# New engine orders, an earlier gather in the expert phase, and a first tap split off for every second pair only

### Which function is being tuned?

```python
xn = _layernorm(x)
# attention: three projections, a causal convolution of 4 taps, silu, a recurrence over time
c = conv_general_dilated((xn @ W_qkv.T), conv_w, depthwise, 4 taps);  q, k, v = split(silu(c))
S = S * exp(g_t);  S = S + k_t (v_t * beta_t);  o_t = q_t S        # 16 heads of 32
s = (o * rsqrt(mean(o * o)) * silu(z)) @ W_out.T
# experts: 8, capacity 1024 tokens each; tokens beyond it keep their own row
h = gelu(xs[expert's tokens] @ W1[e] + b1[e])                       # 512 -> 2048
y = h @ W2[e] + b2[e]                                               # 2048 -> 512
x = x + s * silu(where(kept, y, xs))
```

### Which lines change?

Three things change. The lists in `ORDER` are arranged anew, for all five engines. The first tap goes by ScalarE and GpSimd only for the pairs 0, 2 and 4; for 1, 3 and 5 VectorE adds it, as two more steps of the kind that it uses for the middle taps. In the expert phase GpSimd gathers the next pass's rows before it stores those of the pass before, with the row numbers copied to a buffer of their own (`tok_out`); the products and sums of the routed rows move from GpSimd to VectorE, spread over steps 2 to 7 of the next pass, and the rows of the tokens without a place are handled in steps 7 to 12, where they were spread over steps 3 to 14.

```diff
     "PE": [
-        ("kT", 0), ("z", 0), ("z", 1), ("xT", 0), ("sc", 0), ("vT", 0), ("gates", 0), ("unit", 0), ("logits", 0), ("out", "prev"), ("route", 0),
-        ("unit", 1), ("kT", 1), ("U", 0), ("unit", 2), ("PV", 0), ("vT", 1), ("inter", 0), ("unit", 3), ("decays", 0), ("sc", 1), ("unit", 4),
+        ("kT", 0), ("z", 0), ("z", 1), ("xT", 0), ("sc", 0), ("vT", 0), ("gates", 0), ("unit", 0), ("logits", 0), ("unit", 1), ("route", 0),
+        ("out", "prev"), ("U", 0), ("kT", 1), ("unit", 2), ("PV", 0), ("inter", 0), ("vT", 1), ("unit", 3), ("unit", 4), ("decays", 0), ("sc", 1),
         ("U", 1), ("unit", 5), ("PV", 1), ("out", 0), ("inter", 1),
...
     "DVE": [
-        ("rms", "prev"), ("stats", 0), ("xn", 0), ("k_sum", 0), ("og", "prev"), ("xT", 0), ("vscale", 0), ("D", 0), ("vp", 0), ("oLo", "prev"),
-        ("kw", 0), ("P", 0), ("logits", 0), ("D", 1), ("softplus", 0), ("route", 0), ("k_sum", 1), ("Sscan", 0), ("kw", 1), ("vscale", 1),
-        ("e_split", 0), ("conv", 0), ("factor", 0), ("vp", 1), ("rms", 0), ("conv", 1), ("og", 0), ("conv", 2), ("cumT", 0), ("P", 1), ("oLo", 0),
-        ("conv", 3), ("Sscan", 1), ("squares", 0), ("conv", 4), ("conv", 5),
+        ("rms", "prev"), ("stats", 0), ("xn", 0), ("og", "prev"), ("k_sum", 0), ("vscale", 0), ("xT", 0), ("vp", 0), ("D", 0), ("oLo", "prev"),
+        ("D", 1), ("kw", 0), ("logits", 0), ("P", 0), ("route", 0), ("softplus", 0), ("Sscan", 0), ("k_sum", 1), ("conv", 0), ("vscale", 1),
+        ("conv", 1), ("vp", 1), ("rms", 0), ("e_split", 0), ("factor", 0), ("conv", 2), ("og", 0), ("kw", 1), ("cumT", 0), ("P", 1), ("conv", 3),
+        ("oLo", 0), ("squares", 0), ("Sscan", 1), ("conv", 4), ("conv", 5),
     ],
     "POOL": [
-        ("halo", 0), ("halo", 1), ("halo", 2), ("qd", 0), ("og", "prev"), ("halo", 3), ("rms", "prev"), ("tap", 0), ("cd", 0), ("cd", 1),
-        ("halo", 4), ("tap", 1), ("slots", 0), ("tap", 2), ("route", 0), ("og", 0), ("tap", 3), ("factor", 0), ("halo", 5), ("tap", 4), ("tap", 5),
+        ("rms", "prev"), ("og", "prev"), ("qd", 0), ("halo", 0), ("cd", 0), ("halo", 1), ("halo", 2), ("halo", 3), ("tap", 0), ("halo", 4),
+        ("slots", 0), ("tap", 2), ("halo", 5), ("route", 0), ("factor", 0), ("cd", 1), ("og", 0), ("tap", 4),
     ],
...
+    SPLIT_TAPS = (0, 2, 4)
...
                 elif kind == "conv":
                     U = NU * (g.n + 1) + c
-                    dve.wait_ge(first_tap_ready, U + 1)
                     y = unit_channels(nxt, c)
+                    if c in SPLIT_TAPS:
+                        dve.wait_ge(first_tap_ready, split_taps(g.n + 1, c))
+                    else:
...
+                        for j in range(2):
+                            dve.scalar_tensor_tensor(y[:, j, :], pre[c][:, j, 0:GT], cw[:, 2 * c + j, 0:1], y[:, j, :], ALU.mult, ALU.add).then_inc(tap_step, 1)
...
+        def store_rows(u):
+
+            for t in range(ST):
+                pool.wait_ge(y_done, ST * u + t + 1)
+                pool.sem_inc(pool_held, 1)
+                pool.indirect_dma_start(out=outf, out_offset=bass.IndirectOffsetOnAxis(ap=tok_out[:, t:t + 1].bitcast(U32), axis=0),
+                                        in_=x_rows[:, t, :], in_offset=None, bounds_check=NTOK - 1, oob_is_err=False).then_inc(y_scattered, 16)
...
                     gather(xg, xs_tab, tok[1 - a], xs_gathered)
-                gather(x_rows, xf, tok[a], rows_gathered)
-                gather(s_rows, s_tab, tok[a], rows_gathered)
+                if not (isinstance(u, int) and u == 0):
+                    store_rows(u - 1)
+                    pool.wait_ge(y_scattered, 16 * ST * u)
+                pool.sem_inc(pool_held, 1)
+                pool.tensor_copy(tok_out[:, :], tok[a][:, :]).then_inc(tok_copied, 1)
+                pool.wait_ge(tok_copied, u + 1)
+                gather(x_rows, xf, tok_out, rows_gathered)
+                gather(s_rows, s_tab, tok_out, rows_gathered)
...
-                    if not (last and a == PASSES - 1):
-                        finish_rows(pool, i, t)
-                    pool.wait_ge(y_done, i + 1)
...
-                pool.wait_ge(y_scattered, 16 * ST * (u + 1))
+                if last and a == PASSES - 1:
+                    store_rows(u)
...
+        ROWS_AT = {2: ((0, 0), (1, 0)), 3: ((0, 1), (2, 0), (3, 0)), 4: ((0, 2), (1, 1)), 5: ((1, 2), (2, 1)), 6: ((2, 2), (3, 1)), 7: ((3, 2),)}
+
+        def routed_row(u, t, part):
...
+                dve.tensor_tensor(s_rows[:, t, :], s_rows[:, t, :], y[:, t, :], ALU.mult).then_inc(y_scaled, 1)
+            else:
+                dve.wait_ge(y_scaled, i + 1)
+                dve.tensor_tensor(x_rows[:, t, :], x_rows[:, t, :], s_rows[:, t, :], ALU.add).then_inc(y_done, 1)
...
-                    if f > BASE_AT[0] and f <= BASE_AT[0] + 3 * ST:
-                        base_row(u, (f - 1 - BASE_AT[0]) // 3, (f - 1 - BASE_AT[0]) % 3)
+                    if f in ROWS_AT and not (isinstance(u, int) and u == 0):
+                        for t, part in ROWS_AT[f]:
+                            routed_row(u - 1, t, part)
+                    for n in (2 * (f - 7), 2 * (f - 7) + 1):
+                        if 0 <= n < 3 * ST:
+                            base_row(u, n // 3, n % 3)
```

More of the change, by code:

```diff
@@ L38 @@
     "ACT": [
[L39 to L42, removed]
+        ("rms", "prev"), ("stats", 0), ("kT", 0), ("xn", 0), ("norms", 0), ("xT", 0), ("silu_z", 0), ("oHi", "prev"), ("silu_z", 1), ("gates", 0),
@@ L43 @@
+        ("pre", 0), ("tap", 0), ("logits", 0), ("pre", 1), ("U", 0), ("kT", 1), ("softplus", 0), ("out", "prev"), ("norms", 1), ("pre", 2),
+        ("osq", 0), ("tap", 2), ("pre", 3), ("rms", 0), ("silu", 0), ("decays", 0), ("pre", 4), ("silu", 1), ("oHi", 0), ("squares", 0), ("silu", 2),
+        ("tap", 4), ("U", 1), ("pre", 5), ("silu", 3), ("out", 0), ("silu", 4), ("osq", 1), ("silu", 5),
     ],
     "DVE": [
-        ("rms", "prev"), ("stats", 0), ("xn", 0), ("k_sum", 0), ("og", "prev"), ("xT", 0), ("vscale", 0), ("D", 0), ("vp", 0), ("oLo", "prev"),
@@ L52 @@
-        ("halo", 4), ("tap", 1), ("slots", 0), ("tap", 2), ("route", 0), ("og", 0), ("tap", 3), ("factor", 0), ("halo", 5), ("tap", 4), ("tap", 5),
+        ("rms", "prev"), ("og", "prev"), ("qd", 0), ("halo", 0), ("cd", 0), ("halo", 1), ("halo", 2), ("halo", 3), ("tap", 0), ("halo", 4),
+        ("slots", 0), ("tap", 2), ("halo", 5), ("route", 0), ("factor", 0), ("cd", 1), ("og", 0), ("tap", 4),
     ],
     "SP": [
-        ("eb", 1), ("xn", 0), ("qbd", 1), ("vbd", 0), ("drop_out", 0), ("vbd", 1), ("s_out", "prev"), ("cum_out", 0),
@@ L56 @@
-        ("e_out", 0), ("qbd", "next"), ("cum_in", 0), ("spread", 0), ("s_out", 0), ("xs_out", 0),
+        ("eb", 1), ("qbd", 1), ("xn", 0), ("vbd", 0), ("vbd", 1), ("drop_out", 0), ("xs_out", 0), ("e_out", 0), ("qbd", "next"), ("s_out", "prev"),
+        ("spread", 0), ("cum_out", 0), ("cum_in", 0), ("s_out", 0),
     ],
@@ L326, in phase_a @@
      soft_step, e_raw_ready, e_step, cumT_ready, e_stored, cum_stored, cum_loaded,
-     seen_step, halo_in, pre_ready, tap_ready, first_tap_ready, conv_step, qkv_ready) = (
+     seen_step, halo_in, pre_ready, tap_ready, first_tap_ready, tap_step, conv_step, qkv_ready) = (
          sem(n) for n in (
@@ L331, in phase_a @@
              "soft_step e_raw_ready e_step cumT_ready e_stored cum_stored cum_loaded "
-             "seen_step halo_in pre_ready tap_ready first_tap_ready conv_step qkv_ready").split())
+             "seen_step halo_in pre_ready tap_ready first_tap_ready tap_step conv_step qkv_ready").split())
     (dm_ready, ksq_ready, kss_ready, ksd_ready, rk_ready, vscale_ready, kw_ready, qbd_loaded, qd_ready, vbd_loaded,
@@ L341, in phase_a, with split_taps @@
     ROWS += [W_z[i * P:(i + 1) * P, :] for i in range(QT)] + [W_out[i * P:(i + 1) * P, :] for i in range(QT)]
+    SPLIT_TAPS = (0, 2, 4)
+    def split_taps(n, c):
+        return len(SPLIT_TAPS) * n + sum(i <= c for i in SPLIT_TAPS)
     TURN_BANKS = ("m0", "sc")
@@ L690, in body @@
                     act.wait_ge(pre_ready, U + 1)
-                    after(act, first_tap_ready, U)
+                    after(act, first_tap_ready, split_taps(g.n + 1, c) - 1)
                     for j in range(2):
@@ L904, in body @@
                     U = NU * (g.n + 1) + c
-                    dve.wait_ge(first_tap_ready, U + 1)
                     y = unit_channels(nxt, c)
+                    if c in SPLIT_TAPS:
+                        dve.wait_ge(first_tap_ready, split_taps(g.n + 1, c))
+                    else:
+                        b, done = f"pj{c % 2}", (NU - len(SPLIT_TAPS)) * (g.n + 1) + c + 1 - split_taps(0, c)
+                        dve.wait_ge(pre_ready, U + 1)
+                        dve.wait_ge(emptied[b], g.fill(b, f"u{c}"))
+                        for j in range(2):
+                            dve.scalar_tensor_tensor(y[:, j, :], pre[c][:, j, 0:GT], cw[:, 2 * c + j, 0:1], y[:, j, :], ALU.mult, ALU.add).then_inc(tap_step, 1)
```

(50 more changed lines are left out.)

### What did one profiled run look like?

The page is one execution under the profiler, slowest core; times in us unless marked ns, Lnnn a source line. Parts: engine busy times, 40 slices in busy tenths (PEclk is TensorE's granted clock), DMA queues, the critical chain, the costliest instruction groups (busy, mean ns, idle before and its releaser), DMA issues. The chain is left out here.

```text
span 3282.3 us, 80248 instructions
## 1 busy us (share of the span) xinstructions
PE 2985.0 (91%) x29109; PEld 2572.3 (78%) x29109; DVE 2322.4 (71%) x4378; ACT 1862.1 (57%) x3448; POOL 1328.6 (40%) x1439
## 2 busy tenths in 40 slices
PE   5889889898989898898986999999999999999997
PEld 5878778787878887787875878777887878788786
DVE  4888888888889788888883555555664656556555
ACT  4666666666666666666663544444554444445453
POOL 3444444545444444544542134333232343332333
PEclk9999999999999999999997999999999999999999
DMA  3232322223222322223125151433324132432421
GB/s 93 67 86 60 86 57 83 66 75 86 60 82 59 85 58 82 77 66 88 56 72 197 51 182 56 161 118 118 125 66 156 57 114 95 154 126 89 155 90 57
DMA packets 219637, 304.54 MB, mean 93 GB/s; under 512 B 53391, under 2 KB 103183, under 8 KB 219376
## 3 DMA queue, kind: packets, MB, share of 16 engines
q1 hardware_dynamic: 191728, 243.69, 23.8%
q0 software_dynamic: 27648, 56.81, 5.3%
HBM read 225.70 MB, written 68.26 MB: 90 GB/s over the span
## 5 line engine op out<-in xcount | busy, mean ns | idle before, releaser
L472 PE MATMUL bank_pj<-xT_hi,wT_hi 128*128 128x256 f32 x2048 | 615.4, 300 | 4.6 <-ACT sz L699 4.4
L473 PE MATMUL bank_pj<-xT_lo,wT_hi 128*128 128x256 f32 x2048 | 593.2, 290 | 0.0
L474 PE MATMUL bank_pj<-xT_hi,wT_lo 128*128 128x256 f32 x2048 | 591.4, 289 | 0.0
L1382 DVE TENSOR_TENSOR hid_lo<-hid,hid_hi 128x512 fp32r<-128x512 f32 x256 | 189.1, 739 | 453.3 <-ACT hid_hi L1340 453.3
L472 PEld LDWEIGHTS bank_pj<-xT_hi,wT_hi 128*128 128x128 f32 x2048 | 406.8, 199 | 30.6 <-issue 19.0
L473 PEld LDWEIGHTS bank_pj<-xT_lo,wT_hi 128*128 128x128 f32 x2048 | 407.0, 199 | 0.3 <-issue 0.3
L474 PEld LDWEIGHTS bank_pj<-xT_hi,wT_lo 128*128 128x128 f32 x2048 | 406.3, 198 | 0.0
L911 DVE SCALAR_TENSOR_TENSOR kv<-pre,cw,kv 128x256 f32<-128x256 f32 x512 | 326.4, 682 | 18.6 <-POOL kv L1047 14.1
L1377 DVE TENSOR_TENSOR w_lo<-w_raw,w_hi 128x512 fp32r<-128x512 f32 x256 | 209.3, 818 | 126.9 <-ACT w_hi L1313 126.9
L1313 ACT CAST w_hi<-w_raw 128x512 fp32r<-128x512 f32 x256 | 159.5, 623 | 216.7 <-PE bank_sc L1277 216.7
L1222 POOL DMA_INDIRECT out<-base_x,bdrop x64 | 65.6, 1024 | 484.3 <-DVE base_x L1395 474.8
(11 more groups left out here) (247 smaller groups left out, 8353.8 us busy)
## 6 DMA issues: line engine op xcount, KB each, us to landing
w_raw<-in_W SPq DMA_DIRECT2D x64, 1024.0 KB, 7.4
xg<-in_x SPq DMA_DIRECT2D x32, 512.0 KB, 3.8
qbd<-qc SPq DMA_DIRECT2D x256, 64.0 KB, 2.1
cumbc<-cum_tab SPq DMA_DIRECT2D x128, 128.0 KB, 3.0
EB<-e_tab SPq DMA_DIRECT2D x256, 64.0 KB, 2.3
xs_tab<-xs SPq DMA_DIRECT2D x32, 512.0 KB, 3.1
vbd<-v_tm SPq DMA_DIRECT2D x256, 64.0 KB, 2.0
s_tab<-s_sb SPq DMA_DIRECT2D x64, 256.0 KB
```

The source lines that it names most:

```text
L472: pe.matmul(dst, ah, bh, start=i == 0, stop=False)
L473: pe.matmul(dst, ah, bl, start=False, stop=False)
L474: mm = pe.matmul(dst, al, bh, start=False, stop=i == len(pairs) - 1)
L1382: dve.tensor_tensor(hid_lo[f % 2][:, :], hid[f % 2][:, :], hid_hi[f % 2][:, :].bitcast(F32), ALU.subtract).then_inc(hid_lo_ready, 1)
```

### How fast was the old version?

| | before |
|---|---|
| median of three runs | 3283.72 us (3277.51 to 3288.53) |
| the profiled execution | 3284.07 us, span 3282.3 us |
| busy share of the span: TensorE, VectorE, ScalarE, GpSimd | 91%, 71%, 57%, 40% |
| first phase, 400 to 1600 us: TensorE, VectorE, ScalarE, GpSimd | 1074.0, 1025.9, 796.3, 567.0 us busy of 1200 |
| groups in that stretch | 23, so 52.2 us each |
| expert phase, 2300 to 3100 us: TensorE, VectorE, ScalarE, GpSimd | 775.8, 465.3, 391.1, 267.0 us busy of 800 |
| granted clock of TensorE in those stretches | 0.95 to 0.96, and 0.98 |
| a row step of 128x512 on GpSimd (`s_rows` times `y`) | 1373 ns |
| a split of 128x512 on VectorE (`hid_lo`) | 739 ns |

### Faster or slower?

The edit saved 3.5% of the run time.

| | before | after |
|---|---|---|
| median | 3285.75 us (4 runs) | 3169.58 us (3165.84 to 3175.51, 4 runs) |
| ratio to before | 1 | 0.9652, 95% interval 0.9628 to 0.9676 |
| profiled span | 3282.3 us | 3166.9 us |
| first weights of the expert phase asked for at | 1755.77 us | 1711.07 us |
| from there to the end | 1526.6 us | 1455.9 us |

The account below looks back on a forecast made before the run. It took TensorE, 97% busy and waiting for gathers, to limit the expert phase, and VectorE's late convolutions beside GpSimd the first phase: 3284 - 60 - 30 gives 3195 us, between 3135 and 3255.

Parts of the forecast that it names:

- forecast -60 us: Expert phase: gather waits of 47.6 us nearly all go, plus another 12 us of slow matmuls.
- TensorE's waits for the gathered rows: Expert phase: 47.6 us behind two token buffers, nearly all expected to go with the gather issued ahead of the store.
- slow matmuls: Expert phase: TensorE runs slower after idle gaps; some 13 gaps at about 1 us each (an estimate), another 12 us.
- The row steps on VectorE: Expert phase: eight steps per pass moved to VectorE cost it about 6 us of an 88 us pass, off the path.
- forecast -30 us: First phase: VectorE gains 3 to 4 us and pays 2.7; net about 1 us per group over 32 groups.
- fewer collisions with GpSimd: First phase: VectorE gains 3 to 4 us per group as its steps are less slowed beside GpSimd.
- the new taps: First phase: six added VectorE steps per group at 0.45 us each cost 2.7 us.
- 0.2 us off each of eight convolution steps: First phase: eight slowed VectorE steps per group each lose 0.2 us, part of its 3 to 4 us gain.
- TensorE's wait for the keys at each group's start: First phase: the 52 us group ends with TensorE waiting 4.66 us for the keys' silu, behind VectorE's late convolutions.

### Why the prediction held, and which of its terms were off

**The outcome in short.** The time fell from 3285.75 to 3169.58 us, a ratio of 0.9652 (0.9628 to 0.9676); 3195 us, within 3135 to 3255, had been forecast. Two causes carry it. In the expert phase the gather of the next pass's rows no longer stands behind the storing of the last pass's: 70.7 us. In the first phase, 44.7 us shorter, VectorE loses less time beside GpSimd's adds, so that with 192 steps more it is busy 27.9 us less; it also waits 16.8 us less. Neither the new orders nor the tap split gives this alone.

**Expert phase: forecast -60 us, measured -70.7 us.** The forecast put 47.6 us on TensorE's waits for the gathered rows and 12 us on slow matmuls behind 13 of these waits. The waits went entirely. With the gather moved ahead and all else as before, the kernel took 3227.26 us, and its expert phase 1455.7 us, as long as with the whole change (1455.9 us). The term that was mis-sized is the slow matmuls. From the first matmul of the expert layers to the last one TensorE took 1494.2 us before (1769.8 to 3264.0) and 1423.0 us after (1725.2 to 3148.2), 71.2 us less; 47.6 are waits, so 23.6 us are matmuls that ran slowly behind them. TensorE's busy time of the phase agrees: 1451.0 us before and 1427.4 us after, for the same 6401 matmuls. Three stretches of the kernel before show it, around one such wait (the stretch, its length, the busy time and instructions of TensorE, its weight loads, VectorE, ScalarE and GpSimd, then the granted clock, the DMA share and GB/s):

```profile
1906.00:1912.00 6.00, 1.73 (x8) 1.11 (x6) 2.59 (x4) 2.07 (x4) 4.59 (x5) 0.97 1.05 391
1913.00:1922.00 9.00, 9.00 (x33) 7.40 (x34) 1.99 (x3) 2.74 (x5) 5.96 (x6) 0.70 0.70 253
1922.00:1940.00 18.00, 18.00 (x85) 14.90 (x84) 9.56 (x15) 9.64 (x17) 0.98 (x1) 1.00 0.33 117
```

TensorE stood idle for most of 6 us, then worked without a gap at a granted clock of 0.70 for 9 us, a mixture of its two levels of 1.2 and 2.4 GHz, and at 1.00 after that. At 0.70 for 9 us it loses 2.7 us behind this gap, one of the longer ones; over 13 gaps 23.6 us are 1.8 us each, where about 1 us had been put. After the change the granted clock of the phase is 0.99, up from 0.97.

**The row steps on VectorE: off the path, as forecast, but only behind the new gather.** The eight steps of a pass were priced as 6 us of VectorE's time, in a pass of 88 us, that nobody waits for. They took 5.5 us (685 and 687 ns each); the pass lasted 93 us before and 89 us after. With them moved alone, and the gather where it was, the kernel took 3426.52 us, 136 us more: the last row is done in step 7 of a pass, and the store, the row numbers and the gather all follow it, so TensorE's waits grew from 47.6 to 165.7 us. That this move would be harmful without the other part was not seen.

**First phase: forecast -30 us, measured -44.7 us.** The forecast let VectorE gain 3 to 4 us per group from fewer collisions with GpSimd and pay 2.7 us for the new taps, net 1 us. VectorE's busy time fell by 27.9 us over 32 groups, 0.9 us each; that step held, in its terms too. The 192 new steps kept VectorE busy for 84 us (55.5 for the keys and values, 28.2 for the queries), 2.6 us per group; so its other steps lost about 112 us, 3.5 us per group. The forecast took 0.2 us off each of eight convolution steps; the 16 of the keys and values in a group lost 0.09 us each, from 684 to 592 ns. Short steps that had run beside GpSimd's work gave more than these: one of 16 elements per partition, which had run beside the add of a first tap, fell from 1307 to 231 ns.

What the forecast left out is waiting. Time of the phase and VectorE's part of it, from the profiles:

| first phase | its end, us | VectorE busy | VectorE idle |
|---|---|---|---|
| before | 1755.7 | 1448.5 | 307.2 |
| the same first phase, with only the gather moved in the expert phase | 1765.3 | 1443.4 | 321.9 |
| tap split alone | 1780.7 | 1476.5 | 304.2 |
| new orders alone, six taps on GpSimd | 1749.5 | 1400.4 | 349.1 |
| the whole change | 1711.0 | 1420.6 | 290.4 |
| the whole change, three idle products on ScalarE | 1720.5 | 1412.1 | 308.4 |
| the whole change, three idle adds on GpSimd | 1779.7 | 1486.3 | 293.4 |

The first two rows are the same code: the idle time differs by 15 us from profile to profile, the busy time by 5 us. The orders take 48.0 us off VectorE's work, as fewer of its steps meet GpSimd's, but with six taps on the other engines it waits 27 to 42 us more, above all for ScalarE (58.6 us for the high part of the transposed rows, where that had been 32.5 us of the same 1200). The split then puts 20.2 us on VectorE and takes 58.7 us of its waits away; the profile of the orders alone ran 12 us above its median, so this is an upper figure. So the parts are not terms of a sum: timed alone they gave 24 us less and 26 us more. VectorE's busy time nearly adds up (-48.0 and +28.0 us alone, -27.9 together); the waits are what doesn't.

Seen from TensorE, the 44.7 us are 25.3 us less idle time and 19.4 us less busy time, for the same 22708 matmuls and at a granted clock of 0.95 before and after. Why the matmuls of this phase took less is not shown.

**What the split takes away.** On top of the new orders the split gave VectorE 84 us of new steps, and its busy time rose by only 20.2 us: its other steps lost about 64 us. Three adds of the same size per group were put back on GpSimd, on data that nobody reads. The kernel took 3237.97 us, about 62 us more than the change; VectorE was busy 65.7 us more and the phase 68.7 us longer. So GpSimd's adds cost time through VectorE, even where no result of theirs is waited for, and being rid of half of them is the split's main gain; some of the 68.7 us can be GpSimd's own later steps coming late, which was not separated. Three products per group put back on ScalarE cost about 4 us, within the intervals; VectorE's idle time was 18.0 us longer with them, little more than two profiles of the same code differ by. What shortens VectorE's waits by 58.7 us stays open: the shorter way to the convolutions of three pairs, ScalarE's shorter list, or new steps that fill time in which VectorE had waited. None of these was shown by itself.

**The wrong picture of the group's end.** The forecast started from TensorE's wait for the keys at each group's start (4.66 us in one group). That wait stayed: 51.1 us before and 55.8 us after, over some 23 groups. The waits that fell are others, that for the normalised rows from 30.7 to 2.5 us above all, and new ones took part of their place (18.9 us for VectorE's `oT_lo`): in 1200 us TensorE was idle for 126.0 us before and 117.7 us after.

**VectorE beside GpSimd.** With the three idle adds back on GpSimd, `over`, a `tensor_scalar` of two elements, took 949 ns beside an add of 1.04 us and 169 ns without it, and `oT_lo`, with two SBUF inputs, 1.52 us beside an add and 0.67 us where GpSimd was idle. The Trainium skill, page "SBUF — State Buffer", section "Who interferes with whom", says that VectorE and GpSimd share one pair of SBUF ports: an instruction of VectorE with two SBUF inputs contends with one of GpSimd that reads SBUF, and a `tensor_scalar` can take the shared pair too, so that the later one waits in full. The traces agree for these operations. The same section of the Trainium skill says that `tensor_reduce` never contends on this chip. The trace agrees for `osum`: after the change 21 of its 64 executions ran beside an add of a first tap, and all 64 took 673 to 687 ns.

### What carries over to other kernels?

Before speeding up the steps ahead of a transfer that is waited for, ask whether the transfer has to stand behind them in its engine's order: moving it cost one small buffer for the row numbers and gave 70.7 us, while moving the steps to a quicker engine, with the gather in its old place, made the kernel 136 us slower. Where VectorE sets the pace, count GpSimd's work at its effect on VectorE: three adds per group, whose results nobody read, lengthened the phase by as much as VectorE's own steps grew. Time the parts of a change together as well as alone: a new order and a new division of work gave 45 us together, and alone 24 us less and 26 us more.

### What did the runs show of the hardware that had not been expected?

A VectorE step of two elements per partition took 870 to 1003 ns in all 32 of its executions with GpSimd's idle add of 128x512 in the place beside it (it began 0.06 to 0.20 us after the add), and 168 to 171 ns in all 32 without it. Here the price of a collision was what was left of the neighbour's time, and not in proportion to the step's own. A step with one input in PSUM and one in SBUF showed no price beside GpSimd's copies: of the 64 executions of `osq<-bank_o,orn` after the change 22 ran beside one and took 691 to 692 ns, the others 690 to 694 ns. And slow steps can be free: in the expert phase VectorE's splits took 806 to 875 ns with the gather moved alone and 685 to 693 ns with the whole change, and that phase lasted 1455.7 and 1455.9 us.
